# Row maxima and scores of an attention head in other groups of matrix tiles per PSUM bank fill

**Trace summary.** The page is one execution under the profiler, slowest core; times in us unless marked ns, Lnnn a source line. Parts: engine busy times, 40 slices in busy tenths (PEclk is TensorE's granted clock), DMA queues, the critical chain, the costliest instruction groups (busy, mean ns, idle before and its releaser), DMA issues.

```text
span 568.9 us, 12782 instructions
## 1 busy us (share of the span) xinstructions
PE 521.8 (92%) x4556; PEld 364.4 (64%) x4556; DVE 453.3 (80%) x1495; ACT 311.5 (55%) x611; POOL 189.1 (33%) x368
## 2 busy tenths in 40 slices
PE   3778799999999999999999999999997988999995
PEld 0566675666676566667666676654653676878884
DVE  4758789889988988997998888796842789788754
ACT  6611467666666766766767666685852352314040
POOL 2250143422323522332353232235733781323200
PEclk9989699999999999999999999996987998999998
DMA  8727534673672947738366495586672542405022
GB/s 279 266 85 113 74 43 76 134 113 62 92 95 39 128 119 94 93 64 108 55 88 95 65 114 75 90 147 192 227 256 88 171 111 44 138 6 154 13 75 74
DMA packets 47062, 61.96 MB, mean 109 GB/s; under 512 B 8821, under 2 KB 24501, under 8 KB 46999
## 3 DMA queue, kind: packets, MB, share of 16 engines
q1 hardware_dynamic: 43702, 50.91, 47.9%
q0 software_dynamic: 3296, 10.23, 5.1%
HBM read 26.91 MB, written 8.66 MB: 63 GB/s over the span
## 4 chain that ended last, share of the span: by engine, by line
PE 63%; DVE 11%; DMA 5%; issue 4%; POOL 3%; ACT 3%; SPq 1%; ACTq 0%; DVEq 0%; POOLq 0%
PE bank L486 14%; PE bank L465 11%; PE bank L1068 10%; PE bank L409 9%; PE bank L490 8%; PE bank L425 5%; DVE bank L696 3%; PE bank L476 2%; DMA X<-in_x 2%; ACT PR L650 1%; DMA KS<-KE 1%; PE bank L1061 1%; POOL PR L815 1%; SPq L916 1%; PE bank L448 1%
## 5 line engine op out<-in xcount | busy, mean ns | idle before, releaser
L696 DVE CUSTOM_DVE_ANT_0 bank<-bank,tri 128x512 f32<-128x512 f32 (+3 forms) x512 | 241.2, 512 | 40.6 <-PE bank L409 36.9
L650 ACT ACTIVATE PR<-bank 128x512 f32<-128x512 f32 (+1 forms) x384 | 192.2, 529 | 87.3 <-PE bank L425 83.9
L815 POOL TENSOR_SCALAR_AFFINE_SELECT PR<-PR 128x256 f32<-128x256 f32 x256 | 98.6, 422 | 260.5 <-ACT PR L650 260.5
L409 PE MATMUL bank<-KS,QS 48*128 48x512 f32 (+3 forms) x512 | 143.0, 340 | 8.9 <-DVE MB L696 3.5
L425 PE MATMUL bank<-QS,KS 50*128 50x512 f32 (+3 forms) x512 | 137.9, 354 | 4.1 <-DMA QS<-MT 2.5
L486 PE MATMUL bank<-HT,WQ 64*128 64x512 f32 (+1 forms) x372 | 109.7, 404 | 2.4 <-DVE HT L1579 2.3
L486 PE MATMUL bank<-HT,WK 64*128 64x512 f32 (+1 forms) x372 | 108.8, 403 | 0.0
L409 PEld LDWEIGHTS bank<-KS,QS 48*128 48x128 f32 x512 | 88.2, 190 | 30.3 <-issue 13.7
L425 PEld LDWEIGHTS bank<-QS,KS 50*128 50x128 f32 x512 | 81.9, 190 | 18.8 <-ACT PR L650 9.5
L465 PE MATMUL bank<-PR,V 128*17 128x512 f32 (+3 forms) x1024 | 85.3, 453 | 1.2 <-POOL PR L815 1.2
L696 DVE DVE_READ_ACCUMULATOR2_ANT MB<- 128x1 f32 x512 | 71.8, 140 | 0.0
(11 more groups left out here) (137 smaller groups left out, 560.9 us busy)
## 6 DMA issues: line engine op xcount, KB each, us to landing
QS<-QE SPq DMA_DIRECT2D x90, 128.0 KB, 4.4
KS<-KE SPq DMA_DIRECT2D x90, 128.0 KB, 6.5
ao_dram<-AO SPq DMA_DIRECT2D x16, 256.0 KB, 3.1
AON<-ao_dram POOLq DMA_DIRECT2D x4, 1024.0 KB, 6.3
wm_late<-in_wmod POOLq DMA_DIRECT2D x8, 512.0 KB, 7.6
X<-in_x SPq DMA_DIRECT2D x16, 256.0 KB, 3.5
out<-T SPq DMA_DIRECT2D x16, 256.0 KB, 2.0
XH<-in_x SPq DMA_DIRECT2D x3, 1024.0 KB, 7.3
```

The costliest lines, as they stand in the source:

```text
L409: mm = nc.tensor.matmul(MX[ring_bank[entry]][:, off:off + n], QS[rows(h, 48), f, j, qb * 128:(qb + 1) * 128], KS[rows(h, 48), f, j, 0:n], ...
L650: nc.scalar.activation(PR[:, gi, 2 * h + jj, FILL_OFF[s]:FILL_OFF[s] + n], ST[h][:, 0:n], ACT.Exp, scale=HD ** -0.5).then_inc(s_ex[h], 1)
L696: last = nc.vector.tensor_tensor_reduce(out=bank_[:, off:off + n], in0=bank_[:, off:off + n], in1=tri[:, L - n:L], scale=1.0, scalar=NEG, ...
L815: last = nc.gpsimd.affine_select(out=part, in_=part, compare_op=ALU.is_ge, fill=0.0, base=0, pattern=[[0, 2], [1, 128]], channel_multiplie ...
```

**Starting point.**

| quantity | value |
|---|---|
| median of 3 runs | 571.83 us (570.91 to 573.73) |
| profiled execution: its own time / span | 570.63 us / 568.9 us |
| mean granted clock of TensorE | 0.964 |
| TensorE busy | 521.8 us (92%) |
| VectorE busy | 453.3 us (80%) |
| ScalarE busy | 311.5 us (55%) |
| GpSimd busy | 189.1 us (33%) |

**Task.**

```python
h = _layernorm(x) * (1 + ca) + sa
q, k, v = (h @ Wq.T + bq), (h @ Wk.T + bk), (h @ Wv.T + bv)      # each (4, 32, 512, 16)
scores = einsum('bhqd,bhkd->bhqk', q, k) / sqrt(16)
scores = where(causal, scores, -inf)
att = softmax(scores, axis=-1)
x = x + ga * (einsum('bhqk,bhkd->bhqd', att, v) @ Wo.T + bo)
...                                                               # layer norm, base matrix and low-rank experts
```

**Patch.** The 128-column piece of the second fill goes to the third, behind the 256-column one for the maxima and ahead of it for the scores, so that the exponentials' fills stay contiguous in `PR`. `FILL_OFF`, the width of the exponentials and the ratio of the projection steps follow. The places of the blocks in `PR` (`BLK_OFF`) are the same.

```diff
-FILL_OFF = [0, 512, 1024]
+FILL_OFF = [0, 512, 896]
 P_LEN = 1280
 BLK_OFF = [0, 512, 1024, 896]
...
-ROOM = (9, 11, 6)
+ROOM = (9, 7, 10)
...
-        MAX_PARTS = ([(3, 0)], [(2, 0), (0, 384)], [(1, 0)])
-        SCORE_PARTS = ([(0, 0)], [(1, 0), (3, 384)], [(2, 0)])
+        MAX_PARTS = ([(3, 0)], [(2, 0)], [(1, 0), (0, 256)])
+        SCORE_PARTS = ([(0, 0)], [(1, 0)], [(2, 128), (3, 0)])
...
-            n = [512, 512, 256][s]
+            n = [512, 384, 384][s]
```

**Predicted.** The prediction took TensorE to bound the kernel where the change acts. It subtracted 1.5 us of saved waits and nothing else: 571.8 - 1.5 = 570.3 us, range 565.5 to 577.

**Effect.** Run time went up by 0.64%.

The changed kernel takes 574.14 us (median of 11 runs), the kernel before 570.91 us (median of 11 runs, those above among them). The ratio is 1.0064, with a 95% interval of 1.0037 to 1.0091: 0.6% slower, where 0.3% faster was forecast.

The account below looks back on a forecast made before the run.

Parts of the forecast that it names:

- TensorE binds, VectorE next: From 170 to 290 us TensorE is busy 116.40 of 120.00 us, VectorE 107.14, ScalarE 82.33.
- the durations used: VectorE's four reductions 700, 575, 442 and 330 ns, each read 140 ns; exponentials 599 and 387 ns becoming two of 493 ns.
- So only waits can change: Whole kernel: the same four widths of matmul and reduction remain, so nothing but waits was counted, and nothing for the rest.
- An equal sum: ScalarE, each head: exponentials of 599 and 387 ns become two of 493 ns, with the same total.
- 1.5 of 3.7 us of waits saved: TensorE's waits for VectorE's banks and the exponentials shrink by 1.5 us, as the heavy fills of slots 4 and 10 lighten.
- the two waits: TensorE waiting for VectorE's banks, 3.2 us, and, ahead of scores, for the exponentials, 0.5 us.
- The strongest way to the slower side: VectorE loses about 0.3 us in each of 32 slots 1 and 7, half regained: 576.8 us; over 0.5% slower: 0.26.
- The redistributed steps left out of the sum: Projection steps are redistributed in about the same proportion as VectorE's work; no time was counted for this.

**Why the prediction was wrong.**

**The main cause.** The prediction said that the change removes and adds no work, so that only waits can change, and that 1.5 us of them are saved. But the 128-column pieces of slots 1 and 7 were almost free for TensorE where they were, and cost it time where the change puts them, in slots 2 and 8. Moving only those made the kernel 1.0086 times (1.0048 to 1.0124) the kernel before and a batch of four units 2.0 us longer (93.87 to 95.89 us, from the 9th to the 17th transpose of row maxima); moving only those of slots 4 and 10 gave 1.0015 (0.9983 to 1.0046) and 93.66 us; the whole change gave 1.0064 and 95.74 us. Leaving the pieces of slots 1 and 7 out of the kernel before, and putting them nowhere, made a batch only 0.54 us shorter. A pair below is a maxima piece on one row group and a score piece on the other, which run side by side; a batch has 16 pairs in slots 1 and 7. The next table shows by pairs of slots where a batch becomes longer or shorter than in the kernel before. It is worked out from the starts of the first exponential of each slot in the timelines, units 4 to 7 added up, in us (by this landmark two of the batches come out 0.1 to 0.2 us longer than by the transposes):

```
slots                                 0-1    2-3    4-5    6-7    8-9   10-11    batch
kernel before                                                                    93.87
whole change                         -0.45  +1.38  +0.80  -0.51  +1.30  -0.64    95.75
whole change, k evicted earlier      -0.44  +1.41  -0.40  -0.09  +1.31  -0.40    95.26
new fills, old ratio                 -0.02  +0.91  +0.49  -0.16  +0.83  -0.20    95.73
moved from slots 1 and 7 only        -0.02  +0.91  +0.50  -0.16  +0.80  -0.01    95.89
moved from slots 4 and 10 only       -0.01  +0.01  -0.09  +0.05  +0.02  -0.07    93.77
pieces of slots 1 and 7 left out     -0.27  -0.02  -0.01  -0.19  -0.01  -0.04    93.33
old fills, new ratio                 -0.48  +0.49  +0.43  -0.37  +0.45  -0.43    93.95
```

With the pieces moved from slots 1 and 7 only, slots 2, 3, 8 and 9 pay 1.7 us of the 2.0 us. Slots 4 and 5 pay another 0.5 us, where the v steps of the first unit of a batch wait for k, that is for VectorE to copy the k projection out of its bank. In the whole change with that copy made earlier, the +0.80 us there becomes -0.40 us, and slots 6 to 11 take back 0.7 us of it. Three things make the pieces dearer in slots 2 and 8 than in 1 and 7.

*Almost free in slots 1 and 7.* No projection step stands behind these fills; the second is followed by the probabilities-times-V products. Unit 10, slot 1, second fill, in the timeline of the kernel before (start, duration):

```profile
297.08 0.39 PE L425 MATMUL bank<-QS,KS 50*128 50x384 f32 x1
...
297.31 0.22 PE L425 MATMUL bank<-QS,KS 50*128 50x128 f32 x1
...
297.46 0.62 PE L465 MATMUL bank<-PR,V 128*17 128x512 f32 x4
```

and of the changed kernel, without the piece:

```profile
299.90 0.44 PE L425 MATMUL bank<-QS,KS 50*128 50x384 f32 x1
...
300.26 0.13 PEld L465 LDWEIGHTS bank<-PR,V 128*17 128x17 f32 x8 [0.18 <-issue]
300.26 0.62 PE L465 MATMUL bank<-PR,V 128*17 128x512 f32 x4
```

The first product starts 0.38 us after the 384-column score with the piece between them, and 0.36 us after it without; the room appears as 0.18 us of "issue". It is not so everywhere. Over units 4 to 11, with the pieces and with them left out, this time is 0.38 and 0.37 us in slot 1 and 0.43 and 0.37 us in slot 7; from the first fill to the second it is 0.24 and 0.18 us in slot 1 (0.22 in one unit), while in slot 7 at most 0.03 us is gained, and none in six of the eight units. The four places add up to the 0.54 us a batch. The Trainium skill, "TensorEngine Tiling (Array Packing)", section "Key Properties", says that changing the tiling mode drains TensorE, and these products do follow fills on another tiling. The trace fits that, but "issue" could as well be the sequencer, and no run separates the two.

*Paid for between steps.* In slot 10 the same piece stands between projection steps. With it (kernel before, unit 10) and without it (moved from slots 4 and 10 only; there L486 has line 494):

```profile
315.05 0.34 PE L409 MATMUL bank<-KS,QS 48*128 48x384 f32 x1
...
315.23 0.22 PE L409 MATMUL bank<-KS,QS 48*128 48x128 f32 x1
...
315.29 0.44 PE L486 MATMUL bank<-HT,WK 64*128 64x512 f32 x1
...
315.57 0.39 PE L486 MATMUL bank<-HT,WK 64*128 64x512 f32 x1
```

```profile
313.60 0.34 PE L417 MATMUL bank<-KS,QS 48*128 48x384 f32 x1
313.77 0.39 PE L494 MATMUL bank<-HT,WQ 64*128 64x512 f32 x1
...
314.00 0.39 PE L494 MATMUL bank<-HT,WQ 64*128 64x512 f32 x1
```

From the fill to the second step it is 0.52 us with the piece and 0.40 us without, 0.12 us. In units 4 to 11 the same count gives 0.10 to 0.12 us a pair. It is gained about three times a unit (once in slot 4, twice in slot 10) and paid two to three times (once in slot 5, once or twice in slot 11), so that these nearly cancel. Slots 2 and 8 pay 0.10 us or more for each of their four pairs, and only the 0.03 us a pair of slots 1 and 7 is gained.

*A longer exponential where it is waited for.* The second head of slots 2 and 8 is the first of the slot behind, as the order of the heads turns there. Unit 10, from the exponential of slot 8 to the score of slot 9, kernel before, then moved from slots 1 and 7 only:

```profile
311.07 0.39 ACT L650 ACTIVATE PR<-bank 128x256 f32<-128x256 f32 x1 [0.21 <-PE bank L425]
...
311.51 0.19 PEld L425 LDWEIGHTS bank<-QS,KS 50*128 50x128 f32 x2 [0.25 <-ACT PR L650]
```

```profile
314.58 0.49 ACT L659 ACTIVATE PR<-bank 128x384 f32<-128x384 f32 x1 [0.20 <-PE bank L433]
...
315.12 0.19 PEld L433 LDWEIGHTS bank<-QS,KS 50*128 50x128 f32 x2 [0.30 <-ACT PR L659]
```

TensorE's weight load sits behind the exponential in both, 0.44 and 0.54 us after its start: the 106 ns that the exponential grew by (387 to 493 ns) are on the path. In units 4 to 11 this holds in slot 2 and in slot 8 alike (0.43 to 0.48 us, then 0.54 us each time). The exponential also starts later, as it needs both matmuls of its fill. The Trainium skill, "ScalarE: Activation LUTs", section "Step-by-step: what each stage is for", gives 0.833 ns an element for any function; by 106 ns for 128 more columns, 0.83 ns each, the trace agrees.

**Point by point.**

- *TensorE binds, VectorE next.* Right: TensorE stays busy for 115.83 of 120 us, and the durations used were met within 4 ns.
- *"So only waits can change"*, and 0 us for everything else. This is the step that failed. The same four widths of matmul remain, but what one costs TensorE depends on what stands behind it: 0.03 us a pair in slots 1 and 7, about 0.11 us between steps, and 0.14 to 0.17 us with the longer exponential (with the pieces moved from slots 1 and 7 only, 0.78 became 0.95 us from the second score fill of slot 2 to the first of slot 3, and 0.82 became 0.96 us from slot 8 to 9, means of units 4 to 11). Of the 1.87 us that a batch lost, TensorE's idle time is 0.65 us.
- *"An equal sum"* of the exponentials, 599 + 387 against 2 x 493 ns. The sum is right, but it does not follow that nothing changes: the 387 ns one was waited for in slots 2 and 8, and it grew.
- *1.5 of 3.7 us of waits saved*, as slots 4 and 10 get lighter for VectorE. Not seen: the two waits were 3.7 us before and 3.5 us after. They were also only a part of TensorE's listed waits from 60 to 410 us, 10.1 us before and 11.4 us after.
- *The strongest way to the slower side*: VectorE runs dry in slots 1 and 7, makes up in slots 2 and 8, and TensorE waits for banks 5 us more. The late VectorE is real, but the wait was another. In the first unit of a batch it evicts k 0.34 us later, counted from the first score of slot 3, and the v steps begin 0.34 us later behind it. In the kernel before, then in the changed one:

```profile
160.87 0.98 PE L490 MATMUL bank<-WV,HT 64*128 64x256 f32 x12 [0.17 <-DVE KE L732]
```

```profile
161.98 0.98 PE L490 MATMUL bank<-WV,HT 64*128 64x256 f32 x12 [0.55 <-DVE KE L732]
```

TensorE had three such waits in a batch, 0.77 us together, and has 1.53 us. With k evicted earlier all three were gone and a batch was 0.65 us shorter in the trace, about a third of the loss; the timed ratio, 1.0060 (1.0024 to 1.0096), shows no gain. Waits for the banks of the maxima did not grow (3.2 and 3.0 us).

- *The redistributed steps left out of the sum.* Right: alone they gave 1.0006 (0.9973 to 1.0038).

**Open.** The new fills with the old ratio of steps timed at 1.0107 (1.0057 to 1.0157), the whole change at 1.0064, with the same batch (95.72 and 95.74 us). The intervals overlap. In the traces 1.9 us of difference arise between the 29th and the 31st transpose, in the last batch, where slots of one unit take up to 1.9 us more or less from one kernel to another (slot 3 of unit 14: 4.1 us in the whole change, 2.5 us in the fills alone). No run isolates it. Nor does a run separate the longer exponential from the pair itself in slots 2 and 8; that share is read from the timelines alone.

**What to carry to other kernels.**

Before evening out work between groups of instructions, ask of each group what follows it on the bounding engine: a short matmul ahead of another kind of product or of a wait can be almost free (here 0.03 us a pair), and the same matmul in a dense stream of steps is paid for (0.11 us). Equal sums of a second engine's time do not mean equal latencies; look for the one instance whose end the bounding engine waits for, and lengthen another one instead. A split by position, one half of the moves at a time, finds such a cause faster than a split by kind of edit.

**What the runs showed of the hardware.**

A pair of matmuls of 128 columns on the two row groups cost about 0.11 us between projection steps at a granted clock of 1.00, of which 0.06 us passed before the next step began and the rest before the one behind it. Directly ahead of the products on column groups the same pair cost 0.01 us in one slot and 0.06 us in another (means of eight units, with the pair and without it). From the start of a 384-column score to the first such product it took 0.37 us without the pair in both slots, and 0.38 or 0.43 us with it. An exponential of 384 columns took 106 ns more than one of 256.
